# Last stage of a graph kernel: the four tiles of normalised node rows all scaled on ScalarE, with one semaphore for them

## The chip, the cores and the metric

The kernel runs on one core of one Trainium2 chip. The metric is device time in microseconds of one launch; three runs of the kernel before gave 1147.61, 1148.18 and 1148.95 us, median 1148.18. One more execution was taken with the hardware profiler: it took 1149.28 us, of which the span of its instructions is 1147.5 us.

## The reference, cut to what matters

Two graph layers over 100,000 nodes of 128 features and 25,000 edges sorted by destination. The first layer (a softmax over the edges that share a destination) is done by the stages that the change does not touch. The second is:

```python
def reference_layer_1(h, edge_feat, dist, src, dst, W1, b1, W2, b2, W3, b3):
    bf = exp(-128 * (dist[:, None] - linspace(0, 1, 128)) ** 2)
    bf = ssp(bf @ W1 + b1)                 # ssp(x) = softplus(x) - log 2
    bf = ssp(bf @ W2 + b2)
    msg = h[src] * edge_feat * bf * smooth_cutoff(dist)[:, None]
    node_h = segment_prod(msg, dst)        # a product over the edges of a node
    return ssp(node_h @ W3 + b3)

x = layernorm(x + layer_0(x, ...))
x = layernorm(x + reference_layer_1(x, edge_attr_128, edge_weight, src, dst, ...))
```

`h` is the output of the first layernorm, so each gathered row `h[src]` has to be normalised; the kernel folds the cutoff into the same factor: row times `brc` plus `bnm`, two numbers for each edge.

## The kernel before, in words

Edges are cut into 196 tiles of 128 (one edge for each partition), and four tiles are a quad, so there are 49 quads. Stages A1 and A2 (up to about 570 us in the trace) make the dense rows that no edge touches, and the unnormalised rows of the first layer, which go to a DRAM table, `node_rows`. Stage B, the last one, is where the change lies. It is a software pipeline over quads, written out by hand as one function `step_b(i)` for each engine; step i works on quad i and finishes quads i-1 to i-4. Engines meet only through semaphores.

- GpSimd (POOL) issues indirect DMAs of one tile each and nothing else: four gathers (L463) bring the rows of a quad from `node_rows` into `gathered` (`G` in the code), up to eight quads ahead of the quad that it scatters, and four scatters (L506) take a finished quad from `o` to the output. Each indirect DMA reads its list of row numbers from SBUF. In steady state a turn of its loop is four scatters and four gathers, in that order. It waits for `row_ready` before a quad's scatters.
- SyncE (SP) issues the plain loads: edge weights (L423), the rows of a quad's own nodes (L428, into `gathered` tiles whose gathered rows have been used, so it waits for `hn_ready` of two quads before), edge features (L439), flags (L446).
- VectorE (DVE) takes statistics of the rows of quad i (L1002, L1003, L915 to L922), the running product of quad i-2 (L980, L985, L987, the scan at L991), `hidden` of quad i-1 (L1013), sums and statistics of quad i-3 (L928, L933, L939, L915 to L922), the factors `brc` and `bnm` (L951, L954), two of the four tiles `hn` = row times `brc` plus `bnm` (L962), their product with the edge features (L972) and the filter (L1019).
- ScalarE (ACT) does the logs and exponentials (L1159, L1163, L1165), inverse deviations (L1172, L1175), the other two tiles of `hn` (L1202), the basis functions (L1210, L1214) and the last normalisation of the finished rows `o` (L1221).
- TensorE (PE) does the three matrix products (L1352, L1356, L1361 with L1363) and the transposes (L1371).

`o` has two buffers, so ScalarE may write quad k+2 only when the scatters of quad k have landed. GpSimd's loop stands outside the printed functions:

```python
            for i in range(NQ + 5):
                k = i - 5
                if k >= 0:
                    s = k % 2
                    pool.wait_ge(row_ready, k + 1)
                    wait_past(pool, scattered[s], 64 * (k // 2))
                    # four scatters of quad k from o[s], each incrementing scattered[s] by 16
                if i + LEAD < NQ:
                    gather_rows(i + LEAD)
```

Of the kernel before, what the change touches and what calls it, by code (L numbers as in the profile page):

```python
# [6 lines left out]
QUAD = 4  # L7
# [11 lines left out]
def live(q, n):  # L19

    return not isinstance(q, int) or 0 <= q < n


def wait_past(eng, sem, value):

    if not isinstance(value, int) or value > 0:
        eng.wait_ge(sem, value)
# [33 lines left out]
def back(i, slot, half, k):  # L61

    return i - k, (slot - k) % 2, half + (slot - k) // 2
# [32 lines left out]
def gnn_kernel(nc, x, src_tiles, dst_tiles, next_tiles, weight_tiles, src_flat, dst_flat, weight_flat, attr,  # L96
               W0, W1, b1, W2, b2, W3, b3, eye, iota1, mu, out):
    F32, BF16, F16, I32 = mybir.dt.float32, mybir.dt.bfloat16, mybir.dt.float16, mybir.dt.int32
    ALU, ACT, AX = mybir.AluOpType, mybir.ActivationFunctionType, mybir.AxisListType
# [4 lines left out]
    NQ = NT // QUAD  # L104
# [12 lines left out]
    with ctx:  # L117
        def sb(name, shape, dt=F32):
            return ctx.enter_context(nc.sbuf_tensor(name, shape, dt))

        def sem(name):
            return ctx.enter_context(nc.semaphore(name))

        def sem2(name):
            return [sem(name + "_0"), sem(name + "_1")]


        G = sb("gathered", [P, NT, F])
# [72 lines left out]
        def take2(*free, **kw):  # L201
            return [take(*free, **kw) for _ in range(2)]
# [23 lines left out]
        for space, n in ((setup_space, XD_FIND - XD_SETUP), (find_space, 4)):  # L226
# [12 lines left out]
        hn, hm = take2(QUAD, F), take2(QUAD, F)  # L239
# [7 lines left out]
        brc, bnm = take2(QUAD), take2(QUAD)  # L247
# [33 lines left out]
        a_done, a_stored = sem("a_done"), sem("a_stored")  # L281
        wrow_in, attr_in, ur_in, cont_in = sem2("wrow_in"), sem2("attr_in"), sem2("ur_in"), sem2("cont_in")
        row_in, scattered = sem2("row_in"), sem2("scattered")
        hn_ready = sem2("hn_ready")
        c_basis, c_l1, c_l2, c_norm_r, c_bvar, c_bmul = (
            sem(n) for n in ("c_basis", "c_l1", "c_l2", "c_norm_r", "c_bvar", "c_bmul"))
        z1_done, h1_ready, z2_done, bf_ready, hm_ready, m_T = (
            sem(n) for n in ("z1_done", "h1_ready", "z2_done", "bf_ready", "hm_ready", "m_T"))
# [7 lines left out]
        def quad_rows(t, q):  # L296

            return t[bass.ds(q * QE, QE), :].rearrange("(j p) f -> p j f", p=P)

        def node_tiles(q):  # L300

            return first_nodes[q] if isinstance(q, int) and q < 2 else G[:, bass.ds(QUAD * (q - 2), QUAD), :]
# [25 lines left out]
        def _(sp):  # L328
# [15 lines left out]
            for dst, off in ((drow_i, 0), (dnext_i, 1), (prow_i, -P), (pnext_i, 1 - P)):  # L344
                for g in range(2):
                    v = dst_flat[base + off + g * H * P:base + off + (g + 1) * H * P].rearrange("(k j) -> k j", j=P)
# [74 lines left out]
            def step_b(q, slot, half):  # L421
                wait_past(sp, z1_done, q - 1)
                sp.dma_start(wrow[slot], weight_flat[bass.ds(q * QE, QE)].partition_broadcast(P)  # L423
                             ).then_inc(wrow_in[slot], 16)

                wait_past(sp, hn_ready[0], q - 1)
                wait_past(sp, hn_ready[1], q - 1)
                sp.dma_start(node_tiles(q), quad_rows(node_rows, q)).then_inc(ur_in[slot], 16)  # L428
                wait_past(sp, hm_ready, q - 1)
                if isinstance(q, int) and q == NQ - 1:  # L430

                    whole, rest = divmod(E - q * QE, P)
                    for j in range(whole):
                        r = q * QE + j * P
                        sp.dma_start(attr_s[slot][:, j, :], attr[r:r + P, :]).then_inc(attr_in[slot], 16)
                    if rest:
                        sp.dma_start(attr_s[slot][0:rest, whole, :], attr[E - rest:E, :]).then_inc(attr_in[slot], 16)
                else:
                    sp.dma_start(attr_s[slot], quad_rows(attr, q)).then_inc(attr_in[slot], 16)  # L439
                k, s, h = back(q, slot, half, 1)  # L440
                if live(k, NQ):
                    load_flags(k, s)

            def load_flags(q, slot):
                wait_past(sp, z3_done, q - 1)
                sp.dma_start(cont[slot], cont_flat[bass.ds(q * QE, QE)].partition_broadcast(P)  # L446
                             ).then_inc(cont_in[slot], 16)

            sweep(sp, 0, B[1], max(B[1], (NQ - 1) // 2 * 2), NQ, step_b)
            load_flags(NQ - 1, (NQ - 1) % 2)  # L450

# [64 lines left out]
        def _(dve):  # L516
            v = nc.vector
# [343 lines left out]
            def step_a2(i, s, h):  # L861
# [39 lines left out]
                else:  # L901
# [8 lines left out]
            bvar, bmul, prod_c, yc = (Chain(dve, c_bvar, BVAR_OPS), Chain(dve, c_bmul, 2),  # L910
                                      Chain(dve, c_prod, PROD_OPS), Chain(dve, c_y, Y_OPS))
# [33 lines left out]
            def norm_factors(q, s, n):  # L945

                if n == 0:
                    dve.wait_ge(c_norm_r, 2 * q + 2)
                    wait_past(dve, hn_ready[0], q - 1)
                    bmul.begin(q)  # L950
                    bmul.add(v.tensor_tensor(brc[s], rs_all[:, bass.ds(2 * QUAD * q, QUAD)], cut[:, bass.ds(QUAD * q, QUAD)], ALU.mult))  # L951
                    return
                bmul.settle()
                bmul.add(v.scalar_tensor_tensor(bnm[s], bsv[s][:, 0, 0:QUAD], -0.5, brc[s], ALU.mult, ALU.mult))  # L954
                bmul.end()

            def norm_rows(q, s):

                bmul.settle()
                wait_past(dve, hm_ready, q - 1)  # L960
                for j in range(QUAD // 2, QUAD):
                    ins = v.tensor_scalar(hn[s][:, j, :], G[:, bass.ds(QUAD * q + j, 1), :], brc[s][:, j:j + 1],  # L962
                                          bnm[s][:, j:j + 1], ALU.mult, ALU.add)
                ins.then_inc(hn_ready[1], 1)

            def modulate(q, s, h):

                dve.wait_ge(hn_ready[0], q + 1)
                dve.wait_ge(hn_ready[1], q + 1)
                dve.wait_ge(attr_in[s], 16 * (h + (ATTR_LOADS if isinstance(q, int) and q == NQ - 1 else 1)))  # L970
                wait_past(dve, m_T, q - 1)
                v.tensor_tensor(hm[s], hn[s], attr_s[s], ALU.mult).then_inc(hm_ready, 1)  # L972
# [36 lines left out]
            def hidden(q, s):  # L1009

                dve.wait_ge(c_l1, 3 * q + 3)
                wait_past(dve, z2_done, q)
                v.scalar_tensor_tensor(h1, Z1[s][:, :], nb1[:, :], l1, ALU.max, ALU.add).then_inc(h1_ready, 1)  # L1013
# [7 lines left out]
            def step_b(i, s, h):  # L1021
                q1_, s1_, h1_ = back(i, s, h, 1)
                q2_, s2_, h2_ = back(i, s, h, 2)
                q, qs, qh = back(i, s, h, 3)

                def product(n):
                    if live(q2_, NQ):
                        running_product(q2_, s2_, h2_, n)

                def beside_rows(n):  # L1030
                    if n == -1:
                        product(3)
                    if n in (3, 1) and live(i, NQ):
                        norm_factors(i, s, 0 if n == 3 else 1)
                    if n == 2 and live(i, NQ):
                        norm_rows(i, s)

                if live(i, NQ):
                    row_stats(i, s, h, product)
                else:  # L1040
                    for n in range(3):
                        product(n)
                if live(q1_, NQ):
                    hidden(q1_, s1_)
                q4, s4, h4 = back(i, s, h, 4)
                if live(q4, NQ):
                    dve.wait_ge(c_yr, 2 * q4 + 2)
                    v.scalar_tensor_tensor(ynm[s4], ysv[s4][:, 0, :], -0.5, yrs[s4], ALU.mult, ALU.mult  # L1048
                                           ).then_inc(ynm_ready, 1)
                if live(q, NQ):  # L1050
                    finish_rows(q, qs, beside_rows)
                else:
                    for n in (-1, 3, 1, 2):
                        beside_rows(n)
                if live(q1_, NQ):
                    modulate(q1_, s1_, h1_)
                    filters(q1_, s1_)
# [4 lines left out]
        def _(act):  # L1062
# [115 lines left out]
            def step_b(i, s, h):  # L1178
                q, qs, qh = back(i, s, h, 3)
# [18 lines left out]
                if live(q1_, NQ):  # L1198
                    act.wait_ge(c_bmul, 2 * q1_ + 2)
                    wait_past(act, hm_ready, q1_ - 1)  # L1200
                    for j in range(QUAD // 2):
                        ins = a(hn[s1_][:, j, :], G[:, bass.ds(QUAD * q1_ + j, 1), :], ACT.Identity,  # L1202
                                bias=bnm[s1_][:, j:j + 1], scale=brc[s1_][:, j:j + 1])
                    ins.then_inc(hn_ready[0], 1)
                if live(i, NQ):

                    act.wait_ge(wrow_in[s], 16 * (h + 1))
# [9 lines left out]
                if live(q4, NQ):  # L1217
                    act.wait_ge(ynm_ready, q4 + 1)
                    wait_past(act, scattered[s4], 64 * h4)
                    for j in range(QUAD):  # L1220
                        ins = a(o[s4][:, j, :], y[s4][:, j, :], ACT.Identity, bias=ynm[s4][:, j:j + 1],  # L1221
                                scale=yrs[s4][:, j:j + 1])
# [188 lines left out]
```

## Time and profile before

| | |
|---|---|
| median of 3 runs | 1148.18 us |
| profiled execution | 1149.28 us, span 1147.5 us |
| stages A1 and A2 | to about 570 us |
| stage B | first gather at 588.94 us, first scatter 638.15 us, last scatter issued at 1138.37 us |
| busy over the span | VectorE 93%, ScalarE 85%, GpSimd 70%, TensorE 60% |

Busy is the share of time in which an engine has an instruction in work; an instruction's time may overlap that of the one behind it, so steps are best read as the distance between two starts. Between 650 us and 1075 us the steps of stage B repeat. The granted clock of TensorE is mostly 0.7 of full there, and in that stage it idles before L1352 in each step. A row of the timeline gives start, time, engine, line, operation, output and inputs, the number of instructions merged into the row, and in brackets the idle time of the engine just before, with what ended it. "issue" there is time in which the engine waited for nothing that the profile shows.

### The profile page before, as it was taken

To read this page: it belongs to the slowest core of one execution; us is meant where nothing else is said; L and a number is where in the kernel's file an instruction comes from. 1 tells how busy PE (TensorE), PEld (TensorE's weight loads), DVE (VectorE), ACT (ScalarE), POOL (GpSimd) and SP (SyncE) were. 2 spreads that over 40 slices of the span, in tenths; PEclk is the share of its full clock that TensorE was granted. 3 is DMA by queue.
4 is the path that set the end of the run, shared out by engine and by line. 5 is a ranking of instruction groups with operands and counts; after the bars stand their busy time and mean duration, and the time that the engine had idled before them with its cause. 6 is when DMAs were issued, how large, how long until landed. Compare 5 with 4: busy or idle time off the path is not lost.

```text
span 1147.5 us, 21377 instructions
## 1 busy us (share of the span) xinstructions
PE 688.6 (60%) x2844; PEld 364.3 (32%) x2913; DVE 1072.6 (93%) x4731; ACT 974.2 (85%) x3781; POOL 805.9 (70%) x788
## 2 busy tenths in 40 slices
PE   0577777777467777777826555555555555555550
PEld 0333333333233333333313332332332332233230
DVE  8999999999889999999938999999999999999993
ACT  1599999999579999999947998998998899899882
POOL 6777767777747777777037677777777777777644
PEclk9999999999789999999966668668767767866875
DMA  6588888888479999999853443443544444354320
GB/s 175 161 272 285 285 270 271 291 279 256 146 240 345 335 342 342 337 344 342 284 163 101 118 116 104 131 127 114 126 138 117 122 138 127 113 136 133 118 78 29
DMA packets 160924, 228.08 MB, mean 199 GB/s; under 512 B 22496, under 2 KB 103104, under 8 KB 160854
## 3 DMA queue, kind: packets, MB, share of 16 engines
q1 hardware_dynamic: 135766, 191.14, 50.8%
q0 software_dynamic: 25088, 36.32, 12.5%
q14 instruction: 64, 0.52, 0.2%
q8 instruction: 6, 0.10, 0.0%
HBM read 165.39 MB, written 77.09 MB: 211 GB/s over the span
## 4 chain that ended last, share of the span: by engine, by line
POOL 30%; DVE 23%; ACT 21%; issue 20%; PE 3%; DMA 1%; SPq 1%; ACTq 1%; DVEq 0%; POOLq 0%; another core or an unknown queue 0%
POOL out_dram L506 17%; POOL gathered L463 13%; ACT work L1119 9%; ACT ajunk L1095 8%; DVE work L541 6%; DVE junk L733 4%; DVE junk L745 2%; DVE work L723 2%; PE bank L1250 1%; ACT work L1086 1%; ACT work L1085 1%; ACT work L1102 1%; DVE work L844 0%; DVE tile L737 0%; DVE work L681 0%
## 5 line engine op out<-in xcount | busy, mean ns | idle before, releaser
L1250 PE MATMUL bank<-work,ident 128*128 128x512 f32 x392 | 219.3, 642 | 105.2 <-ACT work L1119 90.6
L463 POOL DMA_INDIRECT gathered<-node_rows,row_idx x196 | 206.0, 1051 | 104.2 <-issue 60.7
L506 POOL DMA_INDIRECT out_dram<-work,out_idx x196 | 197.8, 1009 | 85.9 <-issue 57.3
L463 POOL DMA_INDIRECT gathered<-in_x,src_i x196 | 204.4, 1043 | 68.0 <-issue 60.9
L463 POOL DMA_INDIRECT work<-in_x,out_idx x196 | 197.4, 1007 | 75.1 <-issue 53.7
L1352 PE MATMUL bank<-work,w2s 128*128 128x512 f32 x98 | 100.7, 1131 | 212.0 <-DVE work L1013 212.0
L1119 ACT ACTIVATE work<-bank,work 128x128 f32<-128x128 f32 x784 | 221.1, 417 | 2.3 <-DVE work L688 0.4
L1095 ACT ACTIVATE ajunk<-bank 128x128 f32<-128x128 f32 x784 | 204.0, 290 | 21.4 <-ACT work L1086 12.0
L1095 ACT ACTIVATION_READ_ACCUMULATOR ajunk<-bank 128x1 f32 x784 | 173.6, 221 | 0.0
L541 DVE BATCH_NORM_STATS2 work<-work 128x6 f32<-128x128 f32 x784 | 172.1, 279 | 0.1
L1250 PEld LDWEIGHTS bank<-work,ident 128*128 128x128 f32 x392 | 63.5, 192 | 168.4 <-ACT work L1119 95.1
L1165 ACT ACTIVATE work<-work,ones 128x512 f32<-128x512 f32 x147 | 105.8, 720 | 1.7
L1356 PE MATMUL bank<-work,w1s 128*128 128x512 f32 x98 | 91.1, 1034 | 17.8 <-ACT work L1214 17.8
L1352 PEld LDWEIGHTS bank<-work,w2s 128*128 128x128 f32 x98 | 23.8, 302 | 225.1 <-DVE work L1013 126.5
L1163 ACT ACTIVATE work<-work 128x512 f32<-128x512 f32 x147 | 91.6, 623 | 1.7
L1363 PEld LDWEIGHTS bank<-w3s,work 128*128 128x128 f32 x392 | 73.7, 262 | 34.2 <-issue 30.7
L1221 ACT ACTIVATE work<-work 128x128 f32<-128x128 f32 x196 | 80.0, 479 | 1.8 <-DVE work L1048 1.8
L1363 PE MATMUL bank<-w3s,work 128*128 128x128 f32 x392 | 69.1, 336 | 8.3 <-DVE work L991 4.6
L1002 DVE BATCH_NORM_STATS2 work<-gathered 128x6 f32<-128x128 f32 x196 | 54.8, 279 | 13.7 <-DMA gathered<-node_rows,row_idx 13.7
L733 DVE SCALAR_TENSOR_TENSOR junk<-bank,src_code,iota 128x128 f32<-128x128 f32 x196 | 63.4, 343 | 0.0
L991 DVE TENSOR_TENSOR_SCAN work<-work 128x512 f32<-128x512 f32 x49 | 62.5, 1275 | 0.0
L844 DVE TENSOR_TENSOR_SCAN work<-work,bank 128x512 f32<-128x512 f32 x49 | 62.0, 1266 | 0.0
(206 smaller groups left out, 1802.2 us busy)
## 6 DMA issues: line engine op xcount, KB each, us to landing
work<-in_x SPq DMA_DIRECT2D x98, 512.0 KB
out_dram<-work SPq DMA_DIRECT2D x97, 512.0 KB
work<-decay_flat SPq DMA_DIRECT2D x49, 256.0 KB
node_rows<-work SPq DMA_DIRECT2D x49, 256.0 KB, 4.7
work<-in_weight_flat SPq DMA_DIRECT2D x49, 256.0 KB, 4.3
work<-cont_flat SPq DMA_DIRECT2D x49, 256.0 KB, 3.8
work<-in_attr SPq DMA_DIRECT2D x48, 256.0 KB, 2.9
gathered<-node_rows SPq DMA_DIRECT2D x47, 256.0 KB, 3.0
```

Of the source, the lines that this page charges most:

```text
L463: nc.gpsimd.indirect_dma_start(dst, None, table, bass.IndirectOffsetOnAxis(ap=idx[:, t:t + 1], axis=0), bounds_check=bound, oob_is_err=Fal ...
L506: nc.gpsimd.indirect_dma_start(out, bass.IndirectOffsetOnAxis(ap=out_idx[:, t:t + 1], axis=0), o[s][:, j, :], None, bounds_check=last_node ...
L541: ins = v.bn_stats(st[i // 2 % 2][:, i % 2 * OCT + j, :], xo[i % 4][:, j, :])
L733: cf.add(v.scalar_tensor_tensor(junk[:, j % 2, :], codes, src_code[:, bass.ds(QUAD * q + j, 1)], iota[:, :], ALU.is_equal, ALU.mult, accum ...
L1095: qs_c.add(a(ajunk[:, j % 2, :], D[s][j // QUAD][:, (j % QUAD) * P:(j % QUAD + 1) * P], ACT.Square, accum_out=qsum[s][:, j:j + 1]))
L1119: ins = a(oo[s][:, j, :], D[s][b][:, (j % QUAD) * P:(j % QUAD + 1) * P], ACT.Copy, scale=scale[s][:, j:j + 1])
L1163: chain.add(a(l, l, ACT.Exp, scale=-1.0))
L1165: chain.add(a(l, l, ACT.Ln, bias=one))
L1250: mm(D[s][b][:, :], ident[:, :], xo[k][:, QUAD * b:QUAD * (b + 1), :], start=True, stop=False)
L1352: mm(Z2[qs][:, :], w2[:, :], h1, start=True, stop=True).then_inc(z2_done, 1)
L1356: mm(Z1[s][:, :], w1[:, :], e0, start=True, stop=True).then_inc(z1_done, 1)
L1363: ins = mm(Z3[qs][:, j * P:(j + 1) * P], prod[qs][:, j * P:(j + 1) * P], w3[:, :], start=False, stop=(j == QUAD - 1))
```

## The change

VectorE's two tiles (tiles 2 and 3 of each quad) go to ScalarE, whose loop now runs over all four; the function `norm_rows` and its place in VectorE's step are gone. The pair of semaphores `hn_ready[0]` (ScalarE's half) and `hn_ready[1]` (VectorE's half) becomes one, incremented once for each quad by ScalarE; every wait for the pair becomes a wait for the one.

```diff
-        hn_ready = sem2("hn_ready")
+        hn_ready = sem("hn_ready")
...
-                wait_past(sp, hn_ready[0], q - 1)
-                wait_past(sp, hn_ready[1], q - 1)
+                wait_past(sp, hn_ready, q - 1)
                 sp.dma_start(node_tiles(q), quad_rows(node_rows, q)).then_inc(ur_in[slot], 16)
...
                 if n == 0:
                     dve.wait_ge(c_norm_r, 2 * q + 2)
-                    wait_past(dve, hn_ready[0], q - 1)
+                    wait_past(dve, hn_ready, q - 1)
...
-            def norm_rows(q, s):
-
-                bmul.settle()
-                wait_past(dve, hm_ready, q - 1)
-                for j in range(QUAD // 2, QUAD):
-                    ins = v.tensor_scalar(hn[s][:, j, :], G[:, bass.ds(QUAD * q + j, 1), :], brc[s][:, j:j + 1],
-                                          bnm[s][:, j:j + 1], ALU.mult, ALU.add)
-                ins.then_inc(hn_ready[1], 1)
-
             def modulate(q, s, h):
 
-                dve.wait_ge(hn_ready[0], q + 1)
-                dve.wait_ge(hn_ready[1], q + 1)
+                dve.wait_ge(hn_ready, q + 1)
...
-                    if n == 2 and live(i, NQ):
-                        norm_rows(i, s)
...
                     wait_past(act, hm_ready, q1_ - 1)
-                    for j in range(QUAD // 2):
+                    for j in range(QUAD):
                         ins = a(hn[s1_][:, j, :], G[:, bass.ds(QUAD * q1_ + j, 1), :], ACT.Identity,
                                 bias=bnm[s1_][:, j:j + 1], scale=brc[s1_][:, j:j + 1])
-                    ins.then_inc(hn_ready[0], 1)
+                    ins.then_inc(hn_ready, 1)
```

VectorE's instructions in one step, from the sums of quad i-3 (L933) to the filter (L1019), before:

```order
L933 SCALAR_TENSOR_TENSOR work<-gathered,rs_all,work 128x128 x4
L939 BN_STATS work<-work 128x6 x4
L951 TENSOR_TENSOR work<-rs_all,cut 128x4
L915 TENSOR_TENSOR work<-work 128x4
L916 TENSOR_TENSOR work<-work 128x4x2
L954 SCALAR_TENSOR_TENSOR work<-work 128x4
L919 TENSOR_TENSOR work<-work 128x4
L962 TENSOR_SCALAR work<-gathered,work 128x128 x2
L922 SCALAR_TENSOR_TENSOR work<-work 128x4
L972 TENSOR_TENSOR work<-work 128x512
L1019 SCALAR_TENSOR_TENSOR work<-bank,nb,work 128x512
```

and the same piece of VectorE's step now (line numbers are those of the changed file: L932 answers to L933, L961 to L972, L1008 to L1019):

```order
L932 SCALAR_TENSOR_TENSOR work<-gathered,rs_all,work 128x128 x4
L938 BN_STATS work<-work 128x6 x4
L950 TENSOR_TENSOR work<-rs_all,cut 128x4
L914 TENSOR_TENSOR work<-work 128x4
L915 TENSOR_TENSOR work<-work 128x4x2
L953 SCALAR_TENSOR_TENSOR work<-work 128x4
L918 TENSOR_TENSOR work<-work 128x4
L921 SCALAR_TENSOR_TENSOR work<-work 128x4
L961 TENSOR_TENSOR work<-work 128x512
L1008 SCALAR_TENSOR_TENSOR work<-bank,nb,work 128x512
```

The two instructions of L962 are gone, and L919 (now L918) stands directly ahead of L922 (now L921), which needs its result.

ScalarE's instructions in its loop, from the log of the hidden layer to the basis functions, before:

```order
L1159 ACTIVATE work<-bank,b1c 128x512
L1172 ACTIVATE work<-work,epst 128x4
L1163 ACTIVATE work<-work 128x512
L1159 ACTIVATE work<-bank 128x512
L1165 ACTIVATE work<-work,ones 128x512
L1163 ACTIVATE work<-work 128x512
L1175 ACTIVATE work<-work 128x4
L1165 ACTIVATE work<-work,ones 128x512
L1202 ACTIVATE work<-gathered,work 128x128 x2
L1210 ACTIVATE work<-work,muneg 128x512
```

and now (L1189 answers to L1202, L1197 to L1210):

```order
L1146 ACTIVATE work<-bank,b1c 128x512
L1159 ACTIVATE work<-work,epst 128x4
L1150 ACTIVATE work<-work 128x512
L1146 ACTIVATE work<-bank 128x512
L1152 ACTIVATE work<-work,ones 128x512
L1150 ACTIVATE work<-work 128x512
L1162 ACTIVATE work<-work 128x4
L1152 ACTIVATE work<-work,ones 128x512
L1189 ACTIVATE work<-gathered,work 128x128 x4
L1197 ACTIVATE work<-work,muneg 128x512
```

Two more instructions stand ahead of the basis functions, and with them ahead of all that follows in ScalarE's step. GpSimd's, SyncE's and TensorE's rows are the same in both.

## Rows read from the trace of the kernel before

**Rows 1.** Engines by stretch: PE, PEld, DVE, ACT, POOL busy, clock, DMA share, GB/s

```profile
850.00:900.00 50.00, 26.69 (x81) 14.18 (x83) 49.83 (x179) 44.80 (x98) 38.41 (x39) 0.76 0.45 123
```

**Rows 2.** Timeline of VectorE: start us, time us, line, shapes, [idle before]

```profile
852.73 0.16 DVE L919 TENSOR_TENSOR work<-work 128x4 f32<-128x4 f32 x1
852.81 0.60 DVE L962 TENSOR_SCALAR work<-gathered,work 128x128 f32<-128x128 f32 x2
853.33 0.15 DVE L922 SCALAR_TENSOR_TENSOR work<-work 128x4 f32<-128x4 f32 x1
```

**Rows 3.** The same view in a step near the end that has no L962

```profile
1116.89 0.16 DVE L919 TENSOR_TENSOR work<-work 128x4 f32<-128x4 f32 x1
1117.09 0.16 DVE L922 SCALAR_TENSOR_TENSOR work<-work 128x4 f32<-128x4 f32 x1
```

**Rows 4.** Timeline of ScalarE in one step

```profile
856.56 0.72 ACT L1165 ACTIVATE work<-work,ones 128x512 f32<-128x512 f32 x1
857.19 0.86 ACT L1202 ACTIVATE work<-gathered,work 128x128 f32 x2
857.96 0.70 ACT L1210 ACTIVATE work<-work,muneg 128x512 f32<-128x512 f32 x1
...
859.43 1.63 ACT L1221 ACTIVATE work<-work 128x128 f32<-128x128 f32 x4
861.40 0.69 ACT L1159 ACTIVATE work<-bank,b2c 128x512 f32<-128x512 f32 x1 [0.34 <-PE bank L1352]
...
862.79 0.72 ACT L1165 ACTIVATE work<-work,ones 128x512 f32<-128x512 f32 x1
864.14 0.69 ACT L1159 ACTIVATE work<-bank,b1c 128x512 f32<-128x512 f32 x1 [0.63 <-DVE work L922]
```

**Rows 5.** Timeline of GpSimd where VectorE is idle or nearly so

```profile
592.71 0.99 POOL L463 DMA_INDIRECT gathered<-node_rows,row_idx  x1 [0.30 <-issue]
594.00 0.99 POOL L463 DMA_INDIRECT gathered<-node_rows,row_idx  x1 [0.30 <-issue]
...
1130.72 0.97 POOL L506 DMA_INDIRECT out_dram<-work,out_idx  x1 [0.30 <-issue]
1131.99 0.97 POOL L506 DMA_INDIRECT out_dram<-work,out_idx  x1 [0.30 <-issue]
```

**Rows 6.** Timeline of GpSimd in steady state, and one instruction of VectorE beside it

```profile
857.80 0.69 DVE L987 TENSOR_TENSOR work<-work 128x512 f32<-128x512 f32 x1
858.24 1.15 POOL L463 DMA_INDIRECT gathered<-node_rows,row_idx  x1 [0.31 <-issue]
...
862.29 1.01 POOL L506 DMA_INDIRECT out_dram<-work,out_idx  x1 [0.31 <-issue]
...
868.86 1.15 POOL L463 DMA_INDIRECT gathered<-node_rows,row_idx  x1 [0.31 <-issue]
```

**Rows 7.** GpSimd while it gathers freely, and one instruction of VectorE beside it

```profile
613.51 1.00 POOL L463 DMA_INDIRECT gathered<-node_rows,row_idx  x1 [0.30 <-issue]
...
615.91 1.22 DVE L991 TENSOR_TENSOR_SCAN work<-work 128x512 f32<-128x512 f32 x1
...
616.43 1.50 POOL L463 DMA_INDIRECT gathered<-node_rows,row_idx  x1 [0.30 <-issue]
...
632.28 1.00 POOL L463 DMA_INDIRECT gathered<-node_rows,row_idx  x1 [0.30 <-issue]
```

**Rows 8.** GpSimd: first scatters of quads 0, 1, 2 and 41

```profile
638.15 1.07 POOL L506 DMA_INDIRECT out_dram<-work,out_idx  x1 [4.88 <-ACT work L1221]
...
649.60 1.01 POOL L506 DMA_INDIRECT out_dram<-work,out_idx  x1 [0.30 <-issue]
...
660.22 1.01 POOL L506 DMA_INDIRECT out_dram<-work,out_idx  x1 [0.30 <-issue]
...
1074.63 1.01 POOL L506 DMA_INDIRECT out_dram<-work,out_idx  x1 [0.30 <-issue]
```

**Rows 9.** Chain that ended last: a scatter to its landing (start us, time us)

```profile
1133.27 2.25 DMA out_dram<-work,out_idx
```

## The prediction

> **What bounds the kernel now.** I read the busy shares by stretch first. In steady state VectorE is busy 49.83 of 50 us, ScalarE 44.80, GpSimd 38.41 [rows 1]: VectorE has no idle time left, ScalarE about a tenth, GpSimd looks idle for a quarter. Then the timeline of one step. On VectorE every instruction starts before the one ahead has ended, and the step repeats every 10.62 us. ScalarE stands still twice in a step, for the second product and for VectorE's L922 [rows 4]. GpSimd shows 0.30 us ahead of every indirect DMA and calls it "issue"; this gap is the same when nothing is waited for, so it belongs to the instruction. Its durations are therefore not its cost, the distance between starts is: 1.30 us for a gather (592.71 to 594.00), 1.27 for a scatter (1130.72 to 1131.99) [rows 5]. Four of each are 4 x 1.30 + 4 x 1.27 = 10.3 us, in a step of 10.62. GpSimd is the engine with the second least room, not the one with the most.
>
> The last view is the one that the change turns on. GpSimd's step is exactly 10.62 (the same gather at 858.24 and 868.86 [rows 6]), as VectorE's is, though its own work is 10.3 and though it does not wait for rows: the scatters at 862.29 start 1.23 us after L1221 has ended (859.43 + 1.63 = 861.06 [rows 4, 6]). So GpSimd is held back by something else. The gather at 858.24 takes 1.15 us instead of 1.00. VectorE's L987, a `tensor_tensor` with two inputs in SBUF, runs from 857.80 to 858.49, and the gather ends 0.90 after L987's end, as if its first 0.1 us had to wait for that end [rows 6]. The same with the scan L991, two SBUF inputs too: it ends at 617.13, and the gather that began at 616.43 took 1.50 and ended at 617.93, 0.80 later [rows 7]. I read it so: an indirect DMA needs, at its start, something that a VectorE instruction with two SBUF inputs holds to its own end; if it starts under one, it is stretched by what is left of it. In steady state these stretches sum to 10.62 - 10.3 = 0.3 us a step, and they keep GpSimd at a fixed place in VectorE's step: were it to gain on VectorE, it would run into L987 earlier and lose the gain. That balance exists only while VectorE's step is longer than 10.3 us.
>
> The Trainium skill, "SBUF — State Buffer", section "Who interferes with whom", has the port that VectorE and GpSimd share: a VectorE instruction with two SBUF inputs contends with a GpSimd instruction that reads SBUF. The stretches above agree with that, the indirect DMA reading its row numbers. The same section infers that `tensor_tensor` does not hold up the generation of descriptors, while `tensor_scalar` in a two-port mode can. By that rule L962 would be the only blocker, and it goes with this change. The 1.15 us beside L987 speaks against it, and I give the case a chance of its own below, in numbers from rows.
>
> **The change part by part.**
> - VectorE loses L962. L919 starts at 852.73 and L922 at 853.33, 0.60 us with L962 between; without it L922 must wait for L919's result, and in a step near the end that has no L962 the same pair stands 0.20 apart [rows 2, 3]. Saved: 0.40 a step, so VectorE's step becomes 10.22.
> - ScalarE gains two L1202. Two take 857.96 - 857.19 = 0.77 us. Its free time in the step: L1221 to L1159 is 1.97 us, and four such instructions at 0.385 need 1.54, so 0.43; L1165 to L1159 is 1.35 where L1165 to L1202 needs 0.63, so 0.72 [rows 4]. Together 1.15. ScalarE's least step is 10.62 - 1.15 + 0.77 = 10.24. I take both waits as cover: the second product comes 2 us after L1013, which nothing delays, while ScalarE now asks for it 0.77 later, and L922 comes 0.40 earlier. If neither were cover, the step would stay at 10.62 or above.
> - The single semaphore: one wait fewer on VectorE and SyncE, both instructions that wait anyway. Nothing either way. SyncE's L428 is released 0.77 later than now, by the end of L1202; what it loads is read by VectorE in the step after, several us later, and a late load would show as a wait at L1003. I cost it at nothing.
> - `hn` itself: L972 stands right behind the L922 that releases ScalarE at 864.14, 6 us after L1202's end at 858.05 [rows 4], so 0.77 of delay is hidden. The basis functions behind L1202 come 0.77 later too; what they feed (L1356, L951) I take as hidden, at most 0.77 a step if it is not.
>
> So the compute engines could run at 10.24 us a step, 0.38 less than now. GpSimd cannot: its own 10.3 is longer even with no stretch at all. So the balance ends, GpSimd falls behind, slides through VectorE's step and meets the two-input instructions (L972, L985, L987 of 0.69 us, L991 of 1.28, four L933) where it happens to be.
>
> **What a free slide costs GpSimd.** The trace has two places where GpSimd is not held at a fixed place. From 613.51 to 632.28 it issues 13 gathers back to back in 18.77 us; 13 x 1.30 is 16.90, so 1.87 lost, 0.144 each, 1.15 for eight [rows 7]. From the first scatter of quad 0 to that of quad 1 is 11.45 us, then 10.62 [rows 8]: 11.45 - 10.3 = 1.15 lost in one step before it fell into place. The other end is the steady 0.3. I take 0.9, nearer to the two places that are like the new situation: GpSimd's step becomes 10.3 + 0.9 = 11.2.
>
> **How far it may fall behind.** ScalarE's L1221 of quad k+2 must wait until the scatters of quad k have landed. They land 3 x 1.27 + 2.25 = 6.1 us after the first of them starts [rows 5, 9], some 6.6 with stretches. From the rows of quad k ready to L1221 of quad k+2 is two steps less 1.63 us: 2 x 10.24 - 1.63 = 18.85. So GpSimd can be 18.85 - 6.6 = 12.2 us late before ScalarE stands still; now it is 1.23. It loses 11.2 - 10.24 = 0.96 a step, and the margin of 11 us is gone after 12 steps. From there ScalarE waits at L1221; L1159 (second log), L1163, L1165 are queued behind it, VectorE's L1019 waits for these, and the whole pipeline runs at GpSimd's 11.2 us.
>
> **The sum.** Steps with both gathers and scatters: from quad 0 to quad 41, 41 steps [rows 8]. Twelve at -0.38 = -4.6; 29 at 11.2 - 10.62 = +0.58, +16.8. Behind them GpSimd has only four scatters in a step and catches up on ScalarE; about four more full compute steps at -0.38, -1.5. The steps before the first scatter, where VectorE and ScalarE wait for each other by turns, I cost at 0 (within 1.5 either way). Sum +10.7. Against the profiled execution's 1149.28 that is 1160.0; the median of the runs is 1.1 lower, so **1159 us**.
>
> The same sum at other losses: with 1.15 a step GpSimd's step is 11.45, the margin lasts 9 steps, -3.4 + 32 x 0.83 - 1.5 = +21.7 (1170). With 0.6 it is 10.9: 17 steps, -6.5 + 24 x 0.28 - 1.5 = -1.3, about break-even. With 0.3 it is 10.6 and the margin lasts 31 steps: -11.8 - 0.2 - 1.5 = -13.5 (1135).
>
> **The rivals.**
> - *GpSimd slips softly.* Held by ScalarE's wait for landings, it finds a place where it loses 0.3 to 0.6 a step. For it: it does find such a place now. Against: the place at 0.3 used L987 as a stop with L991 passed by a hair (the next gather after 858.24 reaches L991's start), and the removal of L962 moves the rest of the step by 0.4. 1135 to 1146, say 1139. Chance 0.13.
> - *No stretch at all once L962 is gone* (what the skill's inference would make of it, if L962 were the cause of the balance). GpSimd's step is 10.3 against 10.24, it falls behind by 0.06 x 41 = 2.5 us, never reaches the margin, and all of -0.38 x 45 = -17 stays: 1131. Against it: L987 and L991. Chance 0.04.
> - *ScalarE's waits stay in part*, the compute step lands at 10.35 to 10.62, and GpSimd stays in balance as now: 0 to -11 us, 1143. For it: ScalarE needs all of its 1.15 us of slack to go. Chance 0.06.
> - The other side from the forecast is the first: its price is -20 us against mine, and it decides below 0.62 us of loss a step.
>
> **How the numbers follow.** Forecast (GpSimd becomes the limit, loss 0.65 to 1.2): 0.77, 1150 to 1172 by itself. The others 0.23. Nearly all of the forecast is slower by over 0.2%, which is 2.3 us and about what a measurement of this kernel can tell from no change: slower 0.76; same 0.04, out of the edges of the forecast and of the soft slip; faster 0.20. The range for 8 in 10 leaves out the case without stretches, the lower half of the soft slip, and a little above 1172: 1137 to 1172.
>
> **What the profile after would show.** Right: L919's successor 0.20 us behind it; four scaled tiles 1.54 us on ScalarE; the first ten steps of scatters near 11.2 us apart on GpSimd while VectorE's steps are 10.2; then VectorE's steps near 11.2 too, idle time on ScalarE at the last normalisation ended by a scatter or its landing, on VectorE at the filter ended by ScalarE; VectorE's busy share in steady state down from 99% to about 91%; GpSimd's mean duration up by 0.07 us. Wrong: VectorE's steps stay at 10.2 to the end; or stay at 10.6 with ScalarE waiting for VectorE as now; or idle time on VectorE at L1003 or L972, which would mean that the later load or the later `hn` is not hidden.

## The result, and the profile after

The changed kernel is slower: 1161.82 us (median of four runs, 1159.55 to 1161.91) against 1148.43 (four runs of the kernel before, one more than the three above), a ratio of 1.0108, 95% interval 1.0095 to 1.0121. The two medians alone would give 1.0117, which lies inside the interval. The forecast was 1159. The profiled execution took 1161.82 us with a span of 1160.0; line numbers below are those of the changed file where it is shown (L462 and L505 are the gathers and scatters, L1208 is ScalarE's last normalisation, L1008 VectorE's filter, L991 its first statistics).

First the same 50 us as in [rows 1] (columns: PE, PEld, DVE, ACT, POOL busy, TensorE clock, DMA share, GB/s):

```profile
850.00:900.00 50.00, 26.12 (x81) 14.35 (x82) 45.48 (x161) 45.77 (x103) 39.02 (x37) 0.73 0.40 115
```

VectorE was busy for 49.83 us there and is now for 45.48, 91%, as forecast: less work, and time in which it stands still. GpSimd completed 37 indirect DMAs in it instead of 39, and was busier.

The waits between 640 and 1080 us (engine, line, what it waited for: total us, times, longest):

```profile
DVE work L1008 <- ACT work L1152: 25.4, 17, 1.9
...
ACT work L1208 <- DMA out_dram<-work,out_idx: 27.2, 20, 1.9
```

ScalarE waits for the landing of scatters, and VectorE waits for ScalarE. Before, neither wait was there. The timeline shows one such stop from end to end, and the stretch that leads to it:

```profile
849.10 1.73 POOL L462 DMA_INDIRECT gathered<-node_rows,row_idx  x1 [0.30 <-issue]
...
851.33 1.65 ACT L1208 ACTIVATE work<-work 128x128 f32<-128x128 f32 x4 [1.83 <-DMA out_dram<-work,out_idx]
...
855.00 0.75 DVE L1008 SCALAR_TENSOR_TENSOR work<-bank,nb,work 128x512 f32<-128x512 f32 x1 [1.76 <-ACT work L1152]
```

ScalarE stands still for 1.83 us before L1208; the three functions of the second product (L1146, L1150, L1152, from 852.88 to 854.96 us) are queued behind it, and VectorE's filter waits 1.76 us for the last of them. The stop is not in every step: most steps of VectorE alternate between 10.3 and 12 us from 770 us on, 11.1 on average.

Where the 12.5 us between the two profiled executions lie is read best from GpSimd's first scatters (quad 0, 41 and 48; the first and the second answer to [rows 8]):

```profile
638.85 1.00 POOL L505 DMA_INDIRECT out_dram<-work,out_idx  x1 [5.46 <-ACT work L1208]
...
1100.17 1.01 POOL L505 DMA_INDIRECT out_dram<-work,out_idx  x1 [0.30 <-issue]
...
1147.09 0.97 POOL L505 DMA_INDIRECT out_dram<-work,out_idx  x1 [0.30 <-issue]
```

| | before | after | later by |
|---|---|---|---|
| quad 0 | 638.15 | 638.85 | 0.7 |
| quad 41 | 1074.63 | 1100.17 | 25.5 |
| quad 48 | 1134.54 | 1147.09 | 12.6 |

In the 41 steps that have both gathers and scatters GpSimd loses 24.8 us (11.25 us a step instead of 10.65); in the seven that have only scatters it gets 13 back, because it had been behind and before it stood waiting for rows there.

### The profile page after: what moved, and what is told of

It reads as the page before. It is cut to its first block, busy times and chain, and to the rows that moved or that the text cites. A ratio compares the mean times of both kernels' runs of the same rounds, so it can differ in the third digit from the quotient of the medians.

```text
span 1160.0 us, 21320 instructions
## 1 busy us (share of the span) xinstructions
PE 698.5 (60%) x2844; PEld 373.2 (32%) x2913; DVE 1054.0 (91%) x4633; ACT 1003.2 (86%) x3879; POOL 828.6 (71%) x788
## 4 chain that ended last, share of the span: by engine, by line
POOL 27%; ACT 25%; DVE 22%; issue 17%; DMA 3%; PE 3%; ACTq 1%; SPq 1%; DVEq 0%; POOLq 0%; another core or an unknown queue 0%
POOL out_dram L505 14%; POOL gathered L462 13%; ACT work L1106 9%; ACT ajunk L1082 8%; DVE work L540 6%; DVE junk L732 4%; DMA out_dram<-work,out_idx 3%; DVE junk L744 2%; DVE work L722 2%; PE bank L1237 1%; ACT work L1150 1%; ACT work L1208 1%; ACT work L1189 1%; ACT work L1146 1%; ACT work L1073 1%
## 5 line engine op out<-in xcount | busy, mean ns | idle before, releaser
L462 POOL DMA_INDIRECT gathered<-node_rows,row_idx x196 | 217.7, 1111 | 104.2 <-issue 55.4
L505 POOL DMA_INDIRECT out_dram<-work,out_idx x196 | 209.3, 1068 | 75.4 <-issue 57.3
L462 POOL DMA_INDIRECT gathered<-in_x,src_i x196 | 204.7, 1044 | 69.0 <-issue 61.7
L462 POOL DMA_INDIRECT work<-in_x,out_idx x196 | 196.7, 1004 | 74.4 <-issue 53.9
L1082 ACT ACTIVATE ajunk<-bank 128x128 f32<-128x128 f32 x784 | 204.0, 289 | 21.9 <-ACT work L1073 11.4
L1208 ACT ACTIVATE work<-work 128x128 f32<-128x128 f32 x196 | 80.5, 481 | 32.2 <-DMA out_dram<-work,out_idx 29.6
L1152 ACT ACTIVATE work<-work,ones 128x512 f32<-128x512 f32 x147 | 105.7, 719 | 1.7
L1343 PE MATMUL bank<-work,w1s 128*128 128x512 f32 x98 | 93.6, 1059 | 18.0 <-ACT work L1201 18.0
L1350 PEld LDWEIGHTS bank<-w3s,work 128*128 128x128 f32 x392 | 81.8, 288 | 36.5 <-issue 32.6
L1150 ACT ACTIVATE work<-work 128x512 f32<-128x512 f32 x147 | 91.5, 622 | 1.7
L1350 PE MATMUL bank<-w3s,work 128*128 128x128 f32 x392 | 78.1, 367 | 8.9 <-DVE work L980 4.6
L1189 ACT ACTIVATE work<-gathered,work 128x128 f32 (+1 forms) x196 | 80.0, 478 | 0.0
L991 DVE BATCH_NORM_STATS2 work<-gathered 128x6 f32<-128x128 f32 x196 | 54.5, 278 | 14.1 <-DMA gathered<-node_rows,row_idx 13.9
L1008 DVE SCALAR_TENSOR_TENSOR work<-bank,nb,work 128x512 f32<-128x512 f32 x49 | 36.7, 748 | 31.3 <-ACT work L1152 31.1
```

The lines of the kernel that those rows point to most:

```text
L462: nc.gpsimd.indirect_dma_start(dst, None, table, bass.IndirectOffsetOnAxis(ap=idx[:, t:t + 1], axis=0), bounds_check=bound, oob_is_err=Fal ...
L505: nc.gpsimd.indirect_dma_start(out, bass.IndirectOffsetOnAxis(ap=out_idx[:, t:t + 1], axis=0), o[s][:, j, :], None, bounds_check=last_node ...
L1082: qs_c.add(a(ajunk[:, j % 2, :], D[s][j // QUAD][:, (j % QUAD) * P:(j % QUAD + 1) * P], ACT.Square, accum_out=qsum[s][:, j:j + 1]))
L1150: chain.add(a(l, l, ACT.Exp, scale=-1.0))
L1152: chain.add(a(l, l, ACT.Ln, bias=one))
L1343: mm(Z1[s][:, :], w1[:, :], e0, start=True, stop=True).then_inc(z1_done, 1)
```

## The experiments

My theory: an indirect DMA that starts while VectorE runs an instruction with two inputs in SBUF is held to that instruction's end; in the kernel before, this keeps GpSimd at a fixed place in VectorE's step of 10.62 us; a compute step shorter than GpSimd's own least step ends that, and the free slide costs more than VectorE gained. Main rival: the two extra instructions on ScalarE make the kernel slow. Each time is compared with runs of the kernel before on the same chip.

**Take ScalarE's extra work away, keep VectorE short.**

```diff
-                    for j in range(QUAD):
+                    for j in range(QUAD // 2):
                         ins = a(hn[s1_][:, j, :], G[:, bass.ds(QUAD * q1_ + j, 1), :], ACT.Identity,
```

> The changed kernel with ScalarE scaling only tiles 0 and 1; tiles 2 and 3 of hn are zeroed once and scaled by nobody, so part of the product is left out. VectorE's step is that of the changed kernel (10.2 us), ScalarE's load is that of the kernel before. Theory (GpSimd falls behind as soon as the compute step is shorter than its own 10.3 us plus stretches): still slower than the kernel before, 1155 to 1168 us, scatters and gathers of one step about 11.1 us apart. Rival (the two extra instructions on ScalarE make it slow): 1131 to 1148 us.

1166.42 us, ratio 1.0150 (1.0134 to 1.0167). The work is gone and the kernel is slower still. Its waits between 750 and 1050 us:

```profile
ACT work L1210 <- DMA out_dram<-work,out_idx: 47.2, 25, 2.2
...
DVE work L1008 <- ACT work L1154: 25.4, 25, 1.4
```

The same two waits. The rival falls: ScalarE's load is not what makes it slow. (GpSimd's step is 11.37 us here, against 11.25 in the changed kernel; that difference was not followed up.)

**Give VectorE its old load back, keep ScalarE's four tiles.**

```diff
+            def filler(q, s):
+                bmul.settle()
+                for j in range(QUAD // 2, QUAD):
+                    v.tensor_scalar(junk[:, j, :], iota[:, :], brc[s][:, j:j + 1],
+                                    bnm[s][:, j:j + 1], ALU.mult, ALU.add)
```

> The changed kernel, ScalarE scales all four tiles, but VectorE still issues two tensor_scalar instructions of 128x128 in the old place, from a constant table into scratch. VectorE's step is 10.6 us again. Theory: GpSimd stays in balance with VectorE, 1148 us within 3. Rival (ScalarE's load): like the changed kernel, 1157 to 1165 us.

1148.34 us, ratio 0.9996 (0.9986 to 1.0005): the time of the kernel before, to 0.1%. Steps are 10.61 us on both engines. ScalarE takes its two extra instructions in its idle time, as the forecast had it.

**Give half of it back.** The same filler, cut down:

```diff
-                for j in range(QUAD // 2, QUAD):
-                    v.tensor_scalar(junk[:, j, :], iota[:, :], brc[s][:, j:j + 1],
-                                    bnm[s][:, j:j + 1], ALU.mult, ALU.add)
+                v.tensor_scalar(score[:, :], wt[:, :], brc[s][:, 0:1], bnm[s][:, 0:1], ALU.mult, ALU.add)
+                v.tensor_scalar(junk[:, 0, 0:QUAD], wt[:, 0:QUAD], brc[s][:, 0:1], bnm[s][:, 0:1], ALU.mult, ALU.add)
```

> The same with less filler on VectorE: one tensor_scalar of 128x196 and one of 128x4, which I estimate from the distances in the trace of before at a step of 10.4 to 10.5 us. Theory: the compute step is longer than GpSimd's 10.3 us, so the balance holds at a smaller loss: faster than both kernels although VectorE does useless work, 1138 to 1145 us. Rival (the filler is only a cost): 1160 us or above; rival (ScalarE's load): 1157 to 1165 us.

1146.06 us, ratio 0.9975 (0.9965 to 0.9985). The filler was dearer than I had estimated: the 128x4 `tensor_scalar` takes 0.19 us from start to start, and the step came to 10.56. So it is above the range I gave, but the sign is as the theory had it and against both rivals: against the changed kernel, useless work on VectorE makes it some 15 us faster. GpSimd is held in place, by the same instruction as in [rows 6] (L982 in this file, L987 there) and by the filler itself, in the place that L962 had:

```profile
851.45 0.38 DVE L959 TENSOR_SCALAR score<-wt,work 128x196 f32<-128x196 f32 x1
851.62 1.06 POOL L505 DMA_INDIRECT out_dram<-work,out_idx  x1 [0.30 <-issue]
...
856.38 0.69 DVE L982 TENSOR_TENSOR work<-work 128x512 f32<-128x512 f32 x1
856.89 1.06 POOL L462 DMA_INDIRECT gathered<-node_rows,row_idx  x1 [0.31 <-issue]
```

The scatter ends 0.85 us after L959's end, the gather 0.88 after L982's. In the kernel without long two-input instructions, further below, the same two of the eight take 0.99 and 1.01. By the medians over 40 steps the two together are 0.13 us longer here, which is what lengthens that kernel's 10.43 to 10.56.

**Three tiles on ScalarE, one on VectorE.**

```diff
-                for j in range(QUAD // 2, QUAD):
+                for j in range(QUAD - 1, QUAD):
                     ins = v.tensor_scalar(hn[s][:, j, :], G[:, bass.ds(QUAD * q + j, 1), :], brc[s][:, j:j + 1],
...
-                    for j in range(QUAD // 2):
+                    for j in range(QUAD - 1):
                         ins = a(hn[s1_][:, j, :], G[:, bass.ds(QUAD * q1_ + j, 1), :], ACT.Identity,
```

> The kernel before with a split of three tiles on ScalarE and one on VectorE. VectorE's step by the distances in the trace is 10.62 - 0.26 = 10.36 us, at the edge of GpSimd's 10.3. Theory: either the balance holds, 1138 to 1142 us, or GpSimd slips and it is 1150 or above; I expect the first with 0.6. Rival (ScalarE's load): halfway, 1152 to 1157 us.

1163.16 us, ratio 1.0122 (1.0105 to 1.0138). The step without waits was 10.31 us, and GpSimd slipped: my 0.6 for the balance was wrong. Three runs tried to find the edge by adding memsets of 128x4 behind the one scaled tile, one, two and four of them:

> Three tiles on ScalarE, one on VectorE (1163 us, step 10.31 us without waits) plus one memset of 128x4 on VectorE that nobody needs, about 0.08 us: step 10.39. Theory: just above GpSimd's 10.3 plus the smallest stretches, so the balance may hold: 1139 to 1142 us with 0.5, else 1150 or above. Rival (useless work only adds): 1163 us or above.

> The same with two such memsets: step 10.47 us. Theory: the balance holds, 1141 to 1145 us, faster than both kernels. Rival (useless work only adds): 1163 us or above.

> Three tiles on ScalarE, one on VectorE, and four memsets of 128x4 on VectorE. Two cost 0.02 us, as they stood in time in which VectorE waits for its own result; two more should cost 0.07 each: step 10.48. Theory: the balance holds, 1141 to 1145 us. Rival (useless work only adds): 1161 us or above.

They gave 1162.41 (1.0104 to 1.0137), 1160.66 (1.0087 to 1.0124) and 1163.41 us (1.0116 to 1.0147): the first on the side I had left open, the other two misses. A memset costs next to nothing where it stands: the steps without waits were 10.33, 10.34 and 10.36 us instead of 10.39, 10.47 and 10.48, since VectorE waits there for its own result. They say less than was meant, but not nothing: with a compute step of 10.36 us GpSimd is not held (its own step is 11.3 us in all four), with one of 10.56 it is.

**Take the contention away.** In the changed kernel each long VectorE instruction gets one of its two SBUF inputs from PSUM, at the same size; the product over edges is not computed.

```diff
-                v.tensor_tensor(hm[s], hn[s], attr_s[s], ALU.mult).then_inc(hm_ready, 1)
+                v.tensor_tensor(hm[s], hn[s] if q < 2 else MT[s][:, :].rearrange("p (a b) -> p a b", b=F),
+                                attr_s[s], ALU.min).then_inc(hm_ready, 1)
...
-                    prod_c.add(v.tensor_tensor(d1, m, d0, ALU.subtract))
+                    prod_c.add(v.tensor_tensor(d1, MT[s][:, :], d0, ALU.subtract))
```

> The changed kernel in which VectorE's long instructions no longer have two inputs in SBUF: one input of L961, L974, L976, L980 and of the four L932 is read from PSUM instead (minimum in place of product where values would grow), so the product over edges is not computed; same sizes and count. Theory (a VectorE instruction with two SBUF inputs holds back an indirect DMA that starts under it): GpSimd's step falls to 10.3 to 10.4 us with hardly any indirect DMA over 1.1 us, ScalarE no longer waits for scatters, the step is the compute engines' own (10.2 plus some 0.05 for each PSUM input, 10.4): 1134 to 1142 us. Rival (the stretches come from DMA traffic or from GpSimd itself): still near 11.1 us a step, 1155 us or above.

1129.05 us, ratio 0.9831 (0.9814 to 0.9847), 5 us better than the range. Groups of instructions between 750 and 1050 us, first of this run, then of the changed kernel (count, busy us, mean ns of one, idle before):

```profile
L462 POOL DMA_INDIRECT gathered<-node_rows,row_idx x115 | 116.4, 1012 | 35.1 <-issue 33.9 <-DMA out_dram<-work,out_idx 1.2
L505 POOL DMA_INDIRECT out_dram<-work,out_idx x116 | 114.3, 985 | 35.3 <-issue 35.3
```

```profile
L462 POOL DMA_INDIRECT gathered<-node_rows,row_idx x108 | 120.0, 1111 | 32.9 <-issue 29.0 <-DMA out_dram<-work,out_idx 4.0
L505 POOL DMA_INDIRECT out_dram<-work,out_idx x108 | 115.9, 1073 | 32.9 <-issue 32.9
```

An indirect DMA takes 0.09 to 0.10 us less on average, GpSimd's step is 10.43 us instead of 11.25, ScalarE does not wait, and the compute step is 10.19. Nothing about the DMAs themselves was changed, so the long stretches come from VectorE's inputs. This kernel computes something else than the reference; the complete kernels below confirm it.

**Give GpSimd's delay more room.** The changed kernel with four `o` buffers.

```diff
-        o = take2(QUAD, F)
+        o = [take(QUAD, F) for _ in range(4)]
...
-                    s = k % 2
+                    s = k % 4
                     pool.wait_ge(row_ready, k + 1)
-                    wait_past(pool, scattered[s], 64 * (k // 2))
+                    wait_past(pool, scattered[s], 64 * (k // 4))
```

> The changed kernel with four buffers for the finished rows instead of two, ScalarE's loop written out straight. Theory: ScalarE's wait for landings is only the place where GpSimd's delay is felt; without it GpSimd's own chain is the limit, steps of 11.2 to 11.5 us throughout, and gathers come late for VectorE near the end instead: 1145 to 1160 us, ScalarE hardly waiting for scatters. Rival (the wait for landings itself is the cost): the time of a 10.2 us step, 1131 us.

1154.16 us, ratio 1.0043 (1.0026 to 1.0059). GpSimd's step is 11.4 us throughout; ScalarE's wait for landings is gone and VectorE waits for gathers in its place:

```profile
DVE work L991 <- DMA gathered<-node_rows,row_idx: 19.8, 17, 1.9
```

So the two buffers are where the delay is felt, not where it arises. Four buffers give back more than half of the loss, since the compute engines are further ahead when the gathers end, and GpSimd works its backlog off with no gap.

**The same with nothing left out.** The products and sums can stay in PSUM without a spare bank: the running product's `m` and `d1` are written in place over the transposes that they come from, the sum `t_` over the last matrix product, and TensorE waits a little longer before it writes there again. Three complete kernels: the kernel before with this, the changed kernel with this, and the changed kernel with this and with `hn` written by ScalarE into the transposes' banks as well, which takes L961's second SBUF input away too.

```diff
-                    prod_c.add(v.scalar_tensor_tensor(m, bf[s], kb2[:, :], MT[s][:, :], ALU.add, ALU.mult))
+                    prod_c.add(v.scalar_tensor_tensor(MT[s][:, :], bf[s], kb2[:, :], MT[s][:, :], ALU.add, ALU.mult))
...
-                    prod_c.add(v.tensor_tensor(d1, m, d0, ALU.subtract))
+                    prod_c.add(v.tensor_tensor(MT[s][:, :], MT[s][:, :], d0, ALU.subtract))
...
-                    wait_past(pe, c_prod, PROD_OPS * (q - 2) + 1)
+                    wait_past(pe, c_prod, PROD_OPS * (q - 2) + 4)
```

> The kernel before, complete, with m, d1 and t_ in PSUM (hn stays in SBUF, so L972 keeps two SBUF inputs). Theory: its bound is VectorE's step of 10.6 us and GpSimd is only carried along, so nearly nothing changes: 1144 to 1149 us; GpSimd now waits for ScalarE's rows or stands behind L972. Rival (the contention costs the kernel before as well): below 1140 us.

> The changed kernel, complete, with m, d1 and t_ in PSUM and hn in SBUF: the same edit as in the run on the kernel before, so the pair shows what the change is worth with four fifths of the contention gone. Theory: compute step 10.2, GpSimd 10.4 to 10.9: 1129 to 1142 us, faster than its counterpart by 0.5 to 1.6%. Rival (the change is bad by itself): slower than its counterpart by about 1%.

> The changed kernel, complete, with the long VectorE inputs moved: the running product's m and d1 are written in place into the transposes' PSUM banks, the sum t_ into the last product's, and ScalarE writes hn into the transposes' banks, so L971 and its neighbours, the scan and the four row sums have one input in SBUF each. Theory: GpSimd's step 10.4 us, compute step 10.2 us, 1129 to 1133 us, faster than both kernels. Rival (the run without these inputs was fast for its missing work): above 1145 us.

| | as it was | m, d1, t_ in PSUM | and hn in PSUM |
|---|---|---|---|
| kernel before | 1 | 0.9986 (0.9976 to 0.9995) | not run |
| changed kernel | 1.0108 (1.0095 to 1.0121) | 0.9853 (0.9838 to 0.9868) | 0.9827 (0.9814 to 0.9841) |

The times are 1147.03, 1131.77 and 1128.49 us, the last one 0.5 us below its range. The contention cost the kernel before next to nothing, since VectorE's 10.6 us step was the limit. With most of it gone, the same change that made the kernel 1.1% slower makes it 1.3% faster (0.9853 against 0.9986). The last is the best version: 20 us faster than the kernel before and 33 faster than the changed one. Beside each other, this last kernel at the scan (L980 now reads PSUM), and the changed kernel at the same place:

```profile
1042.51 1.27 DVE L980 TENSOR_TENSOR_SCAN work<-work,bank 128x512 f32<-128x512 f32 x1
...
1043.03 1.00 POOL L462 DMA_INDIRECT gathered<-node_rows,row_idx  x1 [0.30 <-issue]
```

```profile
728.20 1.27 DVE L980 TENSOR_TENSOR_SCAN work<-work 128x512 f32<-128x512 f32 x1
...
728.72 1.56 POOL L462 DMA_INDIRECT gathered<-node_rows,row_idx  x1 [0.30 <-issue]
```

Both gathers start 0.52 us into the scan. The one beside a scan with one SBUF input takes its usual 1.00 us, the other 1.56, and ends 0.81 us after the scan's end, as the one in [rows 7] did.

GpSimd is still the slower engine in the last kernel, 10.43 us a step against 10.18. Over 41 steps that is some 10 us, just inside the margin of 11 to 12 us, so ScalarE never waits. With more edges the wait for landings should come back; this is an estimate from these steps, and was not run.

## Why the prediction was right, and where its steps were off

- **VectorE's step.** Forecast: L919's successor 0.20 us behind it, step 10.22. Measured in the changed kernel:

```profile
731.72 0.16 DVE L918 TENSOR_TENSOR work<-work 128x4 f32<-128x4 f32 x1
731.92 0.16 DVE L921 SCALAR_TENSOR_TENSOR work<-work 128x4 f32<-128x4 f32 x1
```

  0.20, and the steps before the first wait are 10.20 us.
- **ScalarE's step.** Forecast: 1.54 us for four tiles, both of its waits gone, least step 10.24.

```profile
725.95 1.63 ACT L1189 ACTIVATE work<-gathered,work 128x128 f32 x4
...
727.49 0.71 ACT L1197 ACTIVATE work<-work,muneg 128x512 f32<-128x512 f32 x1
```

  1.54, no wait of ScalarE before the first one for a landing, and in the last kernel, where ScalarE has the same four tiles, the compute step is 10.18, so 10.24 was at least 0.06 too much. The sum took the larger of the two engines and was off by that.
- **GpSimd's step.** Forecast 10.3 + 0.9 = 11.2; measured 11.25 over the 41 steps, 11.63 over the first eight of them. The total was sized well because two errors cancelled: GpSimd's least step is 10.43, not 10.3, and the long stretches add 0.8, not 0.9. The mean duration between 750 and 1050 us rose from 1.05 to 1.11 us for a gather and from 1.00 to 1.07 for a scatter, as forecast (0.07). The missing 0.13 lies where GpSimd changes from scatters to gathers and back. In the last kernel, which has no stretch, the first gather behind the scatters takes 1.05 us and the first scatter behind the gathers 1.01:

```profile
856.54 1.01 POOL L505 DMA_INDIRECT out_dram<-work,out_idx  x1 [0.31 <-issue]
...
861.69 1.05 POOL L462 DMA_INDIRECT gathered<-node_rows,row_idx  x1 [0.30 <-issue]
```

  The second of each kind takes 0.99 and 1.01, the other four 0.97 and 1.00. That kernel's 32 gathers before the first scatter all take 0.99 or 1.00, though VectorE works beside the later ones, and the scatters from 1069 to 1079 us, which follow one another with no gather between, take 0.97 beside a fully busy VectorE. So it is the change of kind that costs, and the prediction had its 1.30 and 1.27 from places with one kind only.
- **The balance.** The prediction put the kernel before's 0.3 us of stretches down to two-input instructions, with L987 as the stop. Of its 10.62, 10.43 is GpSimd's least step, 0.14 the gather beside L987 (1.15 us against 1.01), and 0.05 a scatter that starts at 863.61 under L962 (1.04 us against 0.99). L962 is a `tensor_scalar`, with one tensor input, and the scatter ends 0.87 us after the end of the first of its pair (863.44, 0.34 us long). So there were two stops, and L962 was the smaller one.
- **The margin.** Forecast: used up after 12 steps. ScalarE's first wait for a landing, 0.48 us, comes at 729 us, at the end of GpSimd's eighth step from the first scatter. The larger loss of the early steps explains the difference: eight steps that lose 11.63 - 10.20 = 1.43 make 11.4 us, where 11 were allowed.
- **The sum.** Forecast +12.2 from the 41 steps and -1.5 behind them, +10.7; measured +12.5 from one profiled execution to the other. Read at the starts of VectorE's scan (L991 in the file before, L980 in the changed one), the first nine of the 41 steps give -3.9 us (636.56 to 732.39 before, 636.31 to 728.20 after), the other 32 +15.6 (to 1072.16 and 1083.53), and what is behind them +1.2 (to 1121.51 and 1134.06). The 41 steps were sized well, +11.6 against +12.2. The term behind them had the wrong sign: ScalarE waits for a landing there twice more, 2.4 us, where the forecast had four steps at full speed. The 2.7 us by which this term was off are more than the 1.8 that the sum fell short. VectorE's steps after the margin were taken as even; they alternate between 10.3 and 12 us. The mean of 11.1 is what counts.
- **The edits costed at nothing.** There is no wait of VectorE at its first statistics (L991 in the changed file) or at L961 between 750 and 1050 us, so the later load and the later `hn` are hidden.
- **The rivals.** The soft slip (0.3 to 0.6 a step) did not come about: not here and in none of the four kernels with a step of 10.31 to 10.36. The case without stretches, the one that stood beside the inference in the Trainium skill, "SBUF — State Buffer", section "Who interferes with whom", that `tensor_tensor` does not hold up the generation of descriptors, fell too: L962, a small stop as said, is gone and the long stretches stay, while moving one input of the `tensor_tensor` and scan instructions to PSUM ends them. The section's other sentence, on two SBUF inputs against a GpSimd instruction that reads SBUF, is what the runs show. The third, ScalarE's waits staying in part, is out as well: the steps before the first wait are 10.20 us.

What was off is the edge. The forecast said that the balance exists while VectorE's step is longer than 10.3 us, and the expectations of the runs on three and one tiles were built on it; the runs put it between 10.36 and 10.56, and the 10.43 of the run with hardly any stretch lies between the two. GpSimd's least step had been added up from places where it does only gathers or only scatters.

## What to carry to other kernels

When an engine's step equals another's to 0.01 us though its own work is shorter and no wait shows, something holds it that the profile does not name, and it looks idle or merely "busy". Compare its step with its own work, start to start and over a whole turn of its loop, before you shorten the other's. Work taken off the bounding engine is worth nothing until the next engine's step, with the contention it meets at a free phase, is shorter too: here 0.4 us taken off VectorE exposed 0.8 us of stretches a step on GpSimd. In a kernel where GpSimd's indirect DMAs are near the limit, try one input of the long two-input VectorE instructions in PSUM, in place if there is no spare bank; where VectorE was the limit, it was worth only 0.14%.

## What the runs showed of the hardware

- A 128-row indirect DMA that starts under a VectorE instruction with two inputs in SBUF (`tensor_tensor`, scan) ends 0.8 to 0.9 us after that instruction's end (1.56 us instead of 1.00 under a scan). With one of the inputs in PSUM it is not stretched (1.00 us under a scan).
- One that starts under a `tensor_scalar` of 128x128 or 128x196 in SBUF is stretched in the same way, to 0.85 to 0.87 us after that instruction's end (1.04 and 1.06 us instead of 0.99). Gathers that start only 0.09 us into L962, as in the kernel with three and one tiles, take 1.00 and are not.
- The PSUM input costs VectorE little: in the kernel with all of these inputs moved the compute step is 10.18 us, that of the changed kernel 10.20. I had expected some 0.05 us for each, which made the range of that run too high.
- GpSimd issues a gather every 1.30 us among gathers and a scatter every 1.27 among scatters; four of each by turns take 10.43 with no stretch, as the first ones after each change are up to 0.05 us longer.
- A memset of 128x4 on VectorE behind a `tensor_scalar`, ahead of an instruction that waits for its own engine's result, added 0.01 to 0.02 us to the step; a `tensor_scalar` of 128x4 took 0.19.
